# A deep fp32 hybrid on one core: a clamp moved between engines in the local-attention stacks, and the experts stage rewritten

## The chip, the cores and the metric

One core of a Trainium2 chip runs the whole program, in fp32. The metric is the device time of one execution in microseconds; below 0.2% or so, 9 us, two versions can't be told apart. Engines: TensorE (PE, with its weight loads PEld), VectorE (DVE), ScalarE (ACT), GpSimd (POOL) and SyncE (SP), which issues transfers.

## The reference

x is 4 sequences of 512 tokens, 128 wide (16 tiles of 128 tokens). Eight layers run one after another, each as `x = x + layer(layernorm(x))`: a causal attention, a stack of depth 6, an attention over channels, the stack again, a window attention, the experts, a small attention over the sequences, the experts again.

Each of the 6 blocks of a stack is a local attention with 16 heads of 64 and a gated MLP. Query and key are brought to length one, `t / max(norm(t), 1e-12)`, scaled, turned by rotary tables, and attend within windows of 32 tokens and the window before. That length is what the first edit touches: the kernel computes `(sum of squares)^(-1/2)` as exp(-0.5 ln(...)), with a floor under the sum.

The experts: 16 of them (64 wide) in 4 groups, and a shared one of 128.

```
scores = sigmoid(x @ w_gate.T)
group_scores = top_k(scores by group, 2).sum()     # the best 2 of 4 groups stay open
idx = top_k(scores of the open groups, 4)          # 4 experts of 8
w = scores[idx] / (sum + 1e-6)
out = sum over experts of w * (silu(x w1) * (x w3)) w2 + the shared expert
```

All experts are computed for all tokens and weighted, with zero where an expert isn't chosen.

## The kernel before

Engine programs are written by hand, one per engine and stage; each engine runs its list in order, and semaphores make it wait. Between stages all engines meet (a block ends), and `clear_semaphores` and `layernorm` (L59) run in blocks of their own.

**A stack** (`ffn_stack`, L145) takes 24 rounds (6 blocks times 4 sequences) of 4 steps, one tile per step, in a software pipeline: in one step the newest tile is projected and normed (`t.front`), the one before it has its scores made (`t.attend`), the one before that its output (`t.out`, `t.add`); once in four steps comes an MLP, spread over steps k = 3, 0, 1, 2. The functions `step` of VectorE (L498), ScalarE (L566), GpSimd (L407) and TensorE (L696) give each engine's order. The part that the change touches runs twice per step, for the queries (g = 0) and the keys (g = 1):

- TensorE projects (L634), ScalarE squares (L550), VectorE turns (L444, L449) and sums the squares (L455).
- VectorE clamps the 16 sums of a token from below: `norms = max(sum_sq, least)` (L459).
- ScalarE takes Ln (L555) and Exp (L557), in `rnorm`.
- GpSimd adds the two turned parts (L398) and multiplies by the factors (L404); TensorE turns the result in the next step (L644).

After the second clamp VectorE takes the row maximum (L475) and the difference (L478) of the tile before; ScalarE, after its factors and the copy `v_rows` (L616), the exp (L620). At k = 0 the first two gelus of the MLP come next (L563), with a table load before them, then in the next step the copy `oT` (L571). TensorE waits for the first gelu before `gate(m, 2)` (L689), since it uses the same bank, and for `oT` before it turns the queries into the bank that `oT` empties (L644).

**The experts** (`experts`, L1705) begin after a block for the norm and a block that turns all 16 tiles (`transpose_stream`, L803). The block loads 1.8 MB of weights (L1753 to L1756), makes the gate products of all tiles (L1889), one sigmoid (L1870), and on VectorE the routing for all 16 tiles at once (L1796 to L1833): ranks by comparing each with each, 16 x 16 per token. Then 48 chunks of 384 columns, three per tile: TensorE g (L1916) and u (L1919), ScalarE silu (L1881), VectorE the product (L1855), GpSimd the expert weights (L1776), TensorE turns (L1897), VectorE copies (L1840), TensorE multiplies down into the one bank `ps_out` (L1906), VectorE adds the tile to X (L1844). The first down product of a tile waits for the addition of the tile before (`x_added`).

## Time and profile before

| | us |
|---|---|
| median of 3 runs | 4637.52 (4637.48 to 4642.73) |
| the profiled execution | 4634.08 |
| its span, first to last instruction | 4632.4 |
| first stack, with its start and end | about 480 to 2180 |
| second stack | about 2276 to 3976 |
| first experts | 4172.0 to 4363.3 |
| second experts | 4434.2 to 4626.6 |
| DVE, ACT, POOL busy | 3576.8, 2456.7, 2181.3 |

A row of the timeline merges neighbours of one kind (x16); what stands in brackets at its end is how long the engine had been idle, and what ended that. TensorE's clock is given as a share of its full speed. The busy times are shares of a span with very different stages, so they are read by stretch.

### The profile page before, as it was taken

The page shows a single profiled execution, that of the slowest core. Times are in us where ns is not written, and L with a number is a line of the kernel's source. Part 1 is how long each engine was busy: PE and PEld are TensorE (multiplying, and loading weights), DVE is VectorE, ACT ScalarE, POOL GpSimd, SP SyncE. Part 2 cuts the span into 40 slices and gives each one's busy share as a digit, 9 for nine tenths or more (in the row PEclk, how much of TensorE's full clock was granted, in tenths as well). Part 3 has the DMA queues.
Part 4 walks back from the last instruction along what each step waited for, and adds up shares of the span by engine and source line. Part 5 has one row for each costly group of instructions (what it writes and reads, how often), then busy time and mean ns, then how long its engine had stood idle before and what let it go on. Part 6 is the DMA issues. An engine that isn't in the chain of part 4 may idle for free. (4 is left out here: it accounts for less than half of the span.)

```text
span 4632.4 us, 162662 instructions
## 1 busy us (share of the span) xinstructions
PE 4085.0 (88%) x70368; PEld 2727.7 (59%) x70368; DVE 3576.8 (77%) x5200; ACT 2456.7 (53%) x4238; POOL 2181.3 (47%) x1272
## 2 busy tenths in 40 slices
PE   7999599999999999997489999999999999785638
PEld 4555366666666666665256666666666666574426
DVE  5666688988898898886388988898888888455453
ACT  4655356666666666664246666666666665341111
POOL 0000366666666666663066666666666666121202
PEclk9999899999999999998599999999999999797859
DMA  0000233333333334331033343333334333000000
GB/s 28 20 19 20 72 107 107 98 107 104 99 106 105 107 98 111 104 96 45 14 98 102 98 111 107 107 98 103 104 98 109 107 107 84 9 4 16 3 16 10
DMA packets 235819, 353.89 MB, mean 76 GB/s; under 512 B 35968, under 2 KB 117616, under 8 KB 228976
## 3 DMA queue, kind: packets, MB, share of 16 engines
q1 hardware_dynamic: 235120, 343.60, 27.6%
q8 instruction: 558, 9.14, 0.8%
q14 instruction: 141, 1.16, 0.1%
HBM read 141.08 MB, written 1.05 MB: 31 GB/s over the span
## 5 line engine op out<-in xcount | busy, mean ns | idle before, releaser
L398 POOL TENSOR_TENSOR ffn_qk<-ffn_cos_part,ffn_sin_part 128x1024 f32<-128x1024 f32 x384 | 903.9, 2354 | 310.3 <-DVE ffn_sin_part L449 309.4
L404 POOL TENSOR_TENSOR ffn_qk<-ffn_qk,ffn_norms 128x1024 f32<-128x1024 f32 x384 | 730.4, 1902 | 341.9 <-ACT ffn_norms L557 341.9
L634 PE MATMUL ffn_ps_f<-ffn_w_qk,ffn_R 128*128 128x512 f32 x1536 | 751.3, 612 | 25.1 <-POOL ffn_places L391 11.1
L444 DVE TENSOR_TENSOR ffn_cos_part<-ffn_ps_f,all_table 128x1024 f32<-128x1024 f32 x384 | 470.0, 1224 | 220.3 <-ACT ffn_squares L550 214.7
L411 POOL TENSOR_TENSOR ffn_probs<-ffn_probs,ffn_inv_sum 128x1024 f32<-128x1024 f32 x192 | 365.2, 1902 | 571.7 <-DVE ffn_inv_sum L488 571.7
L459 DVE TENSOR_TENSOR ffn_norms<-ffn_sum_sq,ffn_least 128x16 f32<-128x16 f32 x384 | 498.8, 1299 | 13.3
L449 DVE TENSOR_TENSOR ffn_sin_part<-ffn_ps_f,all_table 128x512 f32<-128x512 f32 x768 | 490.5, 680 | 0.0
L550 ACT ACTIVATE ffn_squares<-ffn_ps_f 128x512 f32<-128x512 f32 x768 | 440.4, 597 | 83.1 <-PE ffn_ps_f L634 82.4
L644 PEld LDWEIGHTS ffn_ps_t<-all_ident,ffn_qk 128*128 128x128 f32 x3072 | 345.1, 142 | 214.0 <-issue 214.0
L644 PE MATMUL ffn_ps_t<-all_ident,ffn_qk 128*128 128x128 f32 x3072 | 404.7, 275 | 73.0 <-ACT ffn_oT L571 64.2
L455 DVE TENSOR_REDUCE ffn_sum_sq<-ffn_squares 128x16 f32<-128x1024 f32 x384 | 463.7, 1207 | 0.0
L682 PEld LDWEIGHTS ffn_ps_t<-ffn_probsT,ffn_values 64*64 64x64 f32 x24576 | 376.1, 135 | 145.6 <-issue 106.9
L634 PEld LDWEIGHTS ffn_ps_f<-ffn_w_qk,ffn_R 128*128 128x128 f32 x1536 | 263.5, 191 | 228.2 <-issue 186.4
L682 PE MATMUL ffn_ps_t<-ffn_probsT,ffn_values 64*64 64x32 f32 x24576 | 397.4, 220 | 0.0
L726 PE MATMUL ffn_ps_m<-ffn_oT,ffn_w_o 128*128 128x128 f32 x3072 | 377.6, 276 | 1.0 <-ACT ffn_oT L571 0.8
L639 PE MATMUL ffn_ps_f<-ffn_w_v,ffn_R 128*128 128x512 f32 x768 | 367.2, 601 | 12.1 <-DVE ffn_sin_part L449 12.1
L606 ACT ACTIVATE ffn_probsT<-ffn_ps_t 128x1024 f32<-128x1024 f32 x192 | 195.6, 1019 | 329.4 <-PE ffn_ps_t L671 329.4
L726 PEld LDWEIGHTS ffn_ps_m<-ffn_oT,ffn_w_o 128*128 128x128 f32 x3072 | 361.2, 193 | 3.2 <-ACT ffn_oT L571 3.2
L483 DVE TENSOR_REDUCE ffn_row_sum<-ffn_probs 128x16 f32<-128x1024 f32 x192 | 233.7, 1217 | 140.4 <-ACT ffn_probs L620 140.3
L586 ACT ACTIVATE ffn_kT<-ffn_ps_t 128x1024 f32<-128x1024 f32 x192 | 196.5, 1023 | 243.3 <-PE ffn_ps_t L644 242.8
L663 PE MATMUL ffn_ps_s<-ffn_kT,ffn_qT 64*32 64x64 f32 x24576 | 291.6, 225 | 14.2 <-issue 13.8
L663 PEld LDWEIGHTS ffn_ps_s<-ffn_kT,ffn_qT 64*32 64x32 f32 x24576 | 255.9, 105 | 62.2 <-issue 61.9
(347 smaller groups left out, 6599.9 us busy)
## 6 DMA issues: line engine op xcount, KB each, us to landing
ffn_values<-ffn_v_rows SPq DMA_DIRECT2D x1248, 128.0 KB, 2.4
ffn_w_qk<-in_Wqkv SPq DMA_DIRECT2D x48, 1024.0 KB, 5.3
ffn_values<-ffn_v_rows SPq DMA_DIRECT2D x576, 64.0 KB, 2.0
ffn_w_v<-in_Wqkv SPq DMA_DIRECT2D x48, 512.0 KB, 5.9
ffn_w_o<-in_Wo SPq DMA_DIRECT2D x48, 512.0 KB, 4.6
ffn_w<-in_W SPq DMA_DIRECT2D x48, 341.0 KB
attn_a_w_pair<-in_a_qkv SPq DMA_DIRECT2D x32, 192.0 KB, 2.4
ffn_w<-in_W SPq DMA_DIRECT2D x48, 128.0 KB
```

Source lines behind the costliest of these rows:

```text
L398: pool.tensor_tensor(qk[:, g, :], cos_part[:, :], sin_part[:, :], ALU.add).then_inc(summed, 1)
L404: pool.tensor_tensor(view, view, norms[:, g, :].unsqueeze(2).to_broadcast([P, HEADS, DH]), ALU.mult).then_inc(qk_ready, 1)
L444: dve.tensor_tensor(cos_part[:, :].rearrange("p (h e) -> p h e", e=DH), ps_f[:, :].rearrange("p (h e) -> p h e", e=DH), cos, ALU.mult)
L449: last = dve.tensor_tensor(out[:, :, half, :], src[:, :, 1 - half, :], sin, ALU.mult)
L455: dve.tensor_reduce(sum_sq[:, g, :], squares[:, :, :].rearrange("p b (h e) -> p (b h) e", e=DH), AX.X, ALU.add).then_inc(sumsq_ready, 1)
L459: dve.tensor_tensor(norms[:, g, :], sum_sq[:, g, :], least[:, :], ALU.max).then_inc(clamped, 1)
L550: act.activation(squares[:, c % 2, :], ps_f[:, 512 * (c % 2):512 * (c % 2) + 512], ACT.Square).then_inc(squared, 1)
L634: pe.matmul(ps_f[:, 512 * (c % 2):512 * (c % 2) + 512], R[:, s % B, P * k:P * k + P], w_qk[:, s % 2, 512 * c:512 * c + 512], start=True, s ...
L644: last = pe.transpose(ps_t[:, P * c:P * c + P], qk[:, g, P * c:P * c + P], ident[:, :])
L663: last = pe.matmul(bank[q, h, SEEN * c:SEEN * c + SEEN], qT[rows, c, q], keys, start=False, stop=(c == PAIRS - 1), tile_position=(DH * h, ...
L682: last = pe.matmul(ps_t[DH * h:DH * h + DH, at:at + WINDOW], values[rows, p, w, cols], probsT[rows, h, j, WINDOW * w:WINDOW * w + WINDOW], ...
L726: last = pe.matmul(ps_m[1][:, 0:P], w_o[:, c, :], oT[:, c, :], start=(c == 0), stop=(c == PAIRS - 1))
```

## The change

In the stacks the clamp leaves VectorE. ScalarE gets, ahead of Ln and Exp, a Relu of `sum - 1e-19`, and the Ln adds 1e-19 again as its bias: together the same maximum. `least` shrinks to two columns. The waits move along: the one for `qk_ready` to ScalarE, and VectorE's sum now waits for `clamped` of a step before.

The experts stage is rewritten. `Normed` does norm, turning and copying sequence by sequence inside the experts' block; the copies to `YT` go to ScalarE. The weights are loaded once, in the program's first block, and stay in SBUF for both stages. Routing runs per sequence of four tiles: that of the first before the products begin, that of the others on VectorE between the products of the second and third tile of the sequence before. The top four come from MAX (the eight largest of a row) and MATCH_REPLACE; closed groups get -1, and four columns of padding -2 stand behind the 16. `ps_out` has two banks, `YT` is used in place of the copies `yT`, and the copy `actT` moves from VectorE to ScalarE.

```diff
-        least = new.sb("least", [P, HEADS])
+        least = new.sb("least", [P, 2])
...
-            pool.memset(least[:, :], 1e-19).then_inc(const_ready, 1)
+            pool.memset(least[:, 0:1], 1e-19).then_inc(const_ready, 1)
+            pool.memset(least[:, 1:2], -1e-19).then_inc(const_ready, 1)
...
             def sum_squares(s, k, g):
                 i = TPB * s + k
                 wait(dve, squared, 4 * i + 2 * g + 2)
+                wait(dve, clamped, 2 * i + g - 1)
                 dve.tensor_reduce(sum_sq[:, g, :], squares[:, :, :].rearrange("p b (h e) -> p (b h) e", e=DH),
                                   AX.X, ALU.add).then_inc(sumsq_ready, 1)
-                wait(dve, sumsq_ready, 2 * i + g + 1)
-                wait(dve, qk_ready, 2 * i + g - 1)
-                dve.tensor_tensor(norms[:, g, :], sum_sq[:, g, :], least[:, :], ALU.max).then_inc(clamped, 1)
...
             def rnorm(i, g):
+                wait(act, sumsq_ready, 2 * i + g + 1)
+                wait(act, qk_ready, 2 * i + g - 1)
+                act.activation(norms[:, g, :], sum_sq[:, g, :], ACT.Relu, bias=least[:, 1:2]).then_inc(clamped, 1)
                 wait(act, clamped, 2 * i + g + 1)
-                act.activation(norms[:, g, :], norms[:, g, :], ACT.Ln).then_inc(logged, 1)
+                act.activation(norms[:, g, :], norms[:, g, :], ACT.Ln, bias=least[:, 0:1]).then_inc(logged, 1)
                 wait(act, logged, 2 * i + g + 1)
                 act.activation(norms[:, g, :], norms[:, g, :], ACT.Exp, scale=-0.5).then_inc(rn_ready, 1)
...
+class Normed:
...
+    def vector(self, dve):
+        def measure(b):
...
+        def centre(b):
+            dve.wait_ge(self.rstd_ready, b + 1)
+            for t in range(TPB * b, TPB * b + TPB):
+                dve.tensor_scalar(self.Y[:, slot(t), :], self.X[:, slot(t), :], self.mean_var[:, t, 0:1],
+                                  self.rstd[:, t:t + 1], ALU.subtract, ALU.mult).then_inc(self.centred, 1)
+        measure(0)
+        for b in range(1, B):
+            measure(b)
+            centre(b - 1)
+        centre(B - 1)
+    def scalar(self, act):
+        def factors(b):
+            tiles = slice(TPB * b, TPB * b + TPB)
+            act.wait_ge(self.eps_added, b + 1)
+            act.activation(self.log_var[:, tiles], self.log_var[:, tiles], ACT.Ln).then_inc(self.logged, 1)
+            act.wait_ge(self.logged, b + 1)
+            act.activation(self.rstd[:, tiles], self.log_var[:, tiles], ACT.Exp, scale=-0.5).then_inc(self.rstd_ready, 1)
+        def copy(b):
+            act.wait_ge(self.turned, b + 1)
+            for dst, rows in self.outs(b):
+                act.activation(dst, self.banks[b][rows, :], ACT.Copy).then_inc(self.copied, 1)
+        factors(0)
+        factors(1)
+        for b in range(2, B):
+            factors(b)
+            copy(b - 2)
+        copy(B - 2)
+        copy(B - 1)
+    def tensor(self, pe):
+        for b in range(B):
+            pe.wait_ge(self.centred, TPB * b + TPB)
+            for j in range(TPB):
+                last = pe.transpose(self.banks[b][:, P * j:P * j + P], self.Y[:, slot(TPB * b + j), :], self.ident[:, :])
+            last.then_inc(self.turned, 1)
...
-def experts(nc, tag, X, Y, ident, dram):
+def experts(nc, tag, X, Y, ident, dram, moe):
     LAST = NT * CHUNKS
+    CLOSED, PAD, PICKED = -1.0, -2.0, -3.0
+    w_gate, w_g, w_u, w_d, weights_loaded = moe
...
-        transpose_stream(nc, tag + "_turn", Y, YT, ident)
...
+        allowed = new.sb("allowed", [P, TPB, EXPERTS + TOP_K])
+        top = new.sb("top", [P, TPB, 8])
+        marked = new.sb("marked", [P, TPB, EXPERTS + TOP_K])
+        picked = new.sb("picked", [P, TPB, EXPERTS])
...
-        ps_out = new.ps("ps_out", [P, 512])
-        ps_gate = new.ps("ps_gate", [P, NT * EXPERTS])
...
+        ps_out = [new.ps(f"ps_out{n}", [P, 512]) for n in range(2)]
+        normed = Normed(nc, new, X, Y, ident, [ps_t[0], ps_t[1], ps_out[1], ps_u[1]],
+                        lambda b: [(YT[:, TPB * b:TPB * b + TPB, :].rearrange("p j t -> p (j t)"), slice(0, P))])
...
+            def groups(b):
+                x, y, z, w = (seq(b).rearrange("p t (g k) -> p (t g) k", k=PER_GROUP)[:, :, k]
+                              for k in range(PER_GROUP))
+                dve.tensor_tensor(pairs4[:, 0, :], x, y, ALU.max)
...
+            def open_groups(b):
+                sums = pairs4[:, 4, :].rearrange("p (t g) -> p t g", g=GROUPS)
...
+                link(dve.tensor_scalar(open_[:, :], open_[:, :], float(TOP_GROUPS), None, ALU.is_lt))
...
+                link(dve.tensor_tensor(picked[:, :, :].rearrange(view, k=PER_GROUP), seq(b).rearrange(view, k=PER_GROUP),
+                                       wide, ALU.mult))
+                link(dve.tensor_scalar(open_[:, :], open_[:, :], CLOSED, -CLOSED, ALU.add, ALU.mult))
+                link(dve.tensor_tensor(mine, picked[:, :, :], open_[:, :].rearrange("p (t g) -> p t g", g=GROUPS)
+                                       .unsqueeze(3).to_broadcast([P, TPB, GROUPS, PER_GROUP]), ALU.add))
+            def pick(b):
+                for t in range(TPB):
+                    last = dve.max(top[:, t, :], allowed[:, t, :])
+                link(last)
+                link(dve.memset(top[:, :, TOP_K:8], PAD))
+                for t in range(TPB):
+                    last = dve.match_replace(marked[:, t, :], top[:, t, :], allowed[:, t, :], PICKED)
+                link(last)
+            def weights(b):
+                link(dve.tensor_scalar(picked[:, :, :], marked[:, :, 0:EXPERTS], (PICKED + PAD) / 2, None, ALU.is_lt))
+                link(dve.tensor_tensor(picked[:, :, :], picked[:, :, :], seq(b), ALU.mult))
+                link(dve.tensor_reduce(total[:, :], picked[:, :, :], AX.X, ALU.add))
+                link(dve.tensor_scalar(total[:, :], total[:, :], 1e-6, None, ALU.add))
+                link(dve.reciprocal(total[:, :], total[:, :]))
+                dve.tensor_tensor(combine[:, TPB * b:TPB * b + TPB, 0:EXPERTS], picked[:, :, :],
+                                  total[:, :].unsqueeze(2).to_broadcast([P, TPB, EXPERTS]), ALU.mult).then_inc(combined, 1)
+            def add(i):
+                wait(dve, down_done, CHUNKS * i + CHUNKS)
+                dve.tensor_tensor(X[:, slot(i), :], X[:, slot(i), :], ps_out[i % 2][:, 0:D], ALU.add).then_inc(x_added, 1)
+            normed.vector(dve)
+            groups(0)
+            open_groups(0)
+            pick(0)
+            weights(0)
+            for n in range(LAST):
+                i, c, b = n // CHUNKS, n % CHUNKS, n % 2
+                wait(dve, u_full, n + 1)
+                wait(dve, silu_ready, n + 1)
+                wait(dve, t_full, n - 1)
+                dve.tensor_tensor(act_[:, b, :], silu[:, b, :], ps_u[b][:, 0:CHUNK], ALU.mult).then_inc(act_ready, 1)
+                nxt = i // TPB + 1
+                if nxt < B and i % TPB == 1:
+                    if c == 0:
+                        groups(nxt)
+                    if c == 1:
+                        open_groups(nxt)
+                    if c == 2:
+                        pick(nxt)
+                if nxt < B and i % TPB == 2 and c == 0:
+                    weights(nxt)
+                if c == 2 and i > 0:
+                    add(i - 1)
+            add(NT - 1)
...
-            ranks(allowed[:, :, :], EXPERTS, rank[:, :, :])
...
-                dve.tensor_copy(actT[:, b, :], ps_t[b][:, 0:CHUNK]).then_inc(t_ready, 1)
...
+            def copy_turned(n):
+                wait(act, t_full, n + 1)
+                wait(act, down_done, n - 1)
+                act.activation(actT[:, n % 2, :], ps_t[n % 2][:, 0:CHUNK], ACT.Copy).then_inc(t_ready, 1)
+            for n in range(LAST):
+                wait(act, g_full, n + 1)
+                wait(act, act_ready, n - 1)
+                act.activation(silu[:, n % 2, :], ps_g[n % 2][:, 0:CHUNK], ACT.Silu).then_inc(silu_ready, 1)
+                if n > 0:
+                    copy_turned(n - 1)
+            copy_turned(LAST - 1)
...
+            normed.tensor(pe)
+            pe.wait_ge(weights_loaded, 64)
             for i in range(NT):
-                last = pe.matmul(ps_gate[:, EXPERTS * i:EXPERTS * i + EXPERTS], YT[:, i, :], w_gate[:, :],
+                wait(pe, normed.copied, i // TPB + 1)
...
                 wait(pe, t_ready, n + 1)
                 if c == 0:
-                    wait(pe, x_added, i)
+                    wait(pe, x_added, i - 1)
+                    wait(pe, scored, 1)
...
-def load_stream(nc, x, X, ident, identb):
+def load_stream(nc, dram, X, ident, identb, moe):
...
             sp.wait_ge(loaded, 16 * B)
...
+            sp.dma_start(w_gate[:, :], dram["m_gate"]).then_inc(weights_loaded, 16)
...
+            sp.dma_start(w_d[:, :, :], dram["m_d"].rearrange("(c p) d -> p c d", p=P)).then_inc(weights_loaded, 16)
...
+            if not stage.startswith("moe"):
+                layernorm(nc, stage + "_norm", X, Y)
```

Where the order changes. First ScalarE from the end of step k = 0 of a stack into the next step, as it stands before (`ffn_norms` are the factors, `ffn_hidden` is the gelu's output):

```order
L606 ACTIVATE ffn_probsT<-ffn_ps_t 128x1024
L555 ACTIVATE ffn_norms<-ffn_norms 128x16
L557 ACTIVATE ffn_norms<-ffn_norms 128x16
L616 ACTIVATE ffn_v_rows<-ffn_ps_f 128x1024
L620 ACTIVATE ffn_probs<-ffn_probs 128x1024
L563 ACT_TABLE_LOAD
L563 ACTIVATE ffn_hidden<-ffn_ps_m,ffn_b 128x512 x2
L571 ACTIVATE ffn_oT<-ffn_ps_t 128x2x4x128
```

The same place on ScalarE now:

```order
L609 ACTIVATE ffn_probsT<-ffn_ps_t 128x1024
L556 ACTIVATE ffn_norms<-ffn_sum_sq,ffn_least 128x16
L558 ACTIVATE ffn_norms<-ffn_norms,ffn_least 128x16
L560 ACTIVATE ffn_norms<-ffn_norms 128x16
L619 ACTIVATE ffn_v_rows<-ffn_ps_f 128x1024
L623 ACTIVATE ffn_probs<-ffn_probs 128x1024
L566 ACT_TABLE_LOAD
L566 ACTIVATE ffn_hidden<-ffn_ps_m,ffn_b 128x512 x2
L574 ACTIVATE ffn_oT<-ffn_ps_t 128x2x4x128
```

The Relu stands in front of the Ln; the table load and everything behind it are where they were.

Second VectorE in the experts, before, from the end of the ranks to the first chunks (`moe_act` is the product):

```order
L1815 TENSOR_REDUCE moe_rank<-moe_beats 128x256
L1828 TENSOR_SCALAR moe_rank<-moe_rank 128x256
L1829 TENSOR_TENSOR moe_rank<-moe_rank,moe_scores 128x256
L1830 TENSOR_REDUCE moe_total<-moe_rank 128x16
L1831 TENSOR_SCALAR moe_total<-moe_total 128x16
L1832 RECIPROCAL moe_total<-moe_total 128x16
L1833 TENSOR_TENSOR moe_combine<-moe_rank,moe_total 128x16x16
L1855 TENSOR_TENSOR moe_act<-moe_silu,moe_ps_u 128x384 x2
L1840 COPY moe_actT<-moe_ps_t 128x384
```

VectorE now, in the second and third tile of a sequence (`moe_top`, `moe_marked` and `moe_picked` belong to the new routing):

```order
L1871 TENSOR_REDUCE moe_open<-moe_beats 128x16
L1872 TENSOR_SCALAR moe_open<-moe_open 128x16
L1877 TENSOR_TENSOR moe_picked<-moe_scores,moe_open 128x64
L1879 TENSOR_SCALAR moe_open<-moe_open 128x16
L1880 TENSOR_TENSOR moe_allowed<-moe_picked,moe_open 128x4x16
L1918 TENSOR_TENSOR moe_act<-moe_silu,moe_ps_u 128x384
L1886 MAX moe_top<-moe_allowed 128x8 x4
L1888 MEMSET moe_top 128x4x4
L1890 MATCH_REPLACE moe_marked<-moe_top,moe_allowed 128x20 x4
L1904 TENSOR_TENSOR all_X<-all_X,moe_ps_out 128x128
L1918 TENSOR_TENSOR moe_act<-moe_silu,moe_ps_u 128x384
L1894 TENSOR_SCALAR moe_picked<-moe_marked 128x64
```

What ran once ahead of all products now stands, in part, between the product of one chunk and that of the next, and the copy of `actT` is gone from this engine.

Third ScalarE in the norm of the second experts, before:

```order
L88 ACT_TABLE_LOAD
L88 ACTIVATE moe_norm_rstd<-moe_norm_log_var 128x16
L90 ACT_TABLE_LOAD
L90 ACTIVATE moe_norm_rstd<-moe_norm_rstd 128x16
L61 UNCONDITIONAL_BRANCH
L1867 UNCONDITIONAL_BRANCH
L1870 ACT_TABLE_LOAD
L1870 ACTIVATE moe_scores<-moe_ps_gate 128x256
```

The same norm on ScalarE now, its third and fourth sequence and the copies:

```order
L873 ACT_TABLE_LOAD
L873 ACTIVATE moe_n_log_var<-moe_n_log_var 128x4
L875 ACT_TABLE_LOAD
L875 ACTIVATE moe_n_rstd<-moe_n_log_var 128x4
L880 ACTIVATE moe_YT<-moe_ps_t 128x512
L873 ACT_TABLE_LOAD
L873 ACTIVATE moe_n_log_var<-moe_n_log_var 128x4
L875 ACT_TABLE_LOAD
L875 ACTIVATE moe_n_rstd<-moe_n_log_var 128x4
L880 ACTIVATE moe_YT<-moe_ps_t 128x512
L880 ACTIVATE moe_YT<-moe_ps_out 128x512
L880 ACTIVATE moe_YT<-moe_ps_u 128x512
```

Before there were two table loads in the norm; now there are two per sequence. In the norm of the first experts there are none, before or now.

## Rows read from the trace of the kernel before

**Rows 1.** The page, part 1: busy us, share and instructions of each engine.
```profile
PE 4085.0 (88%) x70368; PEld 2727.7 (59%) x70368; DVE 3576.8 (77%) x5200; ACT 2456.7 (53%) x4238; POOL 2181.3 (47%) x1272
```
**Rows 2.** Busy time by stretch, the two stacks (PE, PEld, DVE, ACT, POOL, clock, DMA).
```profile
480.00:2180.00 1700.00, 1582.19 (x30336) 1044.03 (x30336) 1465.78 (x1769) 1007.50 (x1541) 1027.88 (x535) 0.98 0.37 100
...
2276.00:3976.00 1700.00, 1589.95 (x30355) 1047.33 (x30355) 1463.10 (x1756) 1010.05 (x1547) 1027.95 (x535) 0.98 0.37 99
```
**Rows 3.** Waits of PE from 560 to 2130 us: us in total, times, longest.
```profile
PE ffn_ps_t L644 <- ACT ffn_oT L571: 29.2, 52, 1.1
PE ffn_ps_m L689 <- ACT ffn_hidden L563: 20.2, 22, 1.2
```
**Rows 4.** The same waits of PE from 2356 to 3926 us.
```profile
PE ffn_ps_t L644 <- ACT ffn_oT L571: 29.9, 56, 1.1
PE ffn_ps_m L689 <- ACT ffn_hidden L563: 18.9, 22, 1.2
```
**Rows 5.** Line 459, then the timeline from 1060 us: start, us, engine, instruction [idle before].
```profile
L459 DVE TENSOR_TENSOR ffn_norms<-ffn_sum_sq,ffn_least x384: 646/1304/1829, 522.6 to 3923.0; 128x16 f32<-128x16 f32 x192
...
1060.93 2.35 POOL L398 TENSOR_TENSOR ffn_qk<-ffn_cos_part,ffn_sin_part 128x1024 f32<-128x1024 f32 x1 [0.35 <-DVE ffn_sin_part L449]
...
1062.01 1.30 DVE L459 TENSOR_TENSOR ffn_norms<-ffn_sum_sq,ffn_least 128x16 f32<-128x16 f32 x1
...
1063.35 0.22 ACT L555 ACTIVATE ffn_norms<-ffn_norms 128x16 f32<-128x16 f32 x1 [1.98 <-DVE ffn_norms L459]
...
1065.74 1.06 ACT L620 ACTIVATE ffn_probs<-ffn_probs 128x1024 f32<-128x1024 f32 x1 [0.94 <-DVE ffn_probs L478]
...
1066.81 1.28 ACT L563 ACT_TABLE_LOAD   x1
...
1068.11 1.26 ACT L563 ACTIVATE ffn_hidden<-ffn_ps_m,ffn_b 128x512 f32<-128x512 f32 x2
...
1068.85 1.09 PE L689 MATMUL ffn_ps_m<-ffn_xn,ffn_w 128*85 128x512 f32 x2 [1.20 <-ACT ffn_hidden L563]
...
1070.43 0.74 PE L644 MATMUL ffn_ps_t<-all_ident,ffn_qk 128*128 128x128 f32 x5 [0.49 <-ACT ffn_oT L571]
```
**Rows 6.** Timeline around 1050 us, the change from step 3 to step 0.
```profile
1049.98 1.06 ACT L620 ACTIVATE ffn_probs<-ffn_probs 128x1024 f32<-128x1024 f32 x1 [1.02 <-DVE ffn_probs L478]
...
1050.95 1.01 ACT L571 ACTIVATE ffn_oT<-ffn_ps_t 128x1024 f32<-128x1024 f32 x1
...
1052.10 0.63 PE L644 MATMUL ffn_ps_t<-all_ident,ffn_qk 128*128 128x128 f32 x4 [0.62 <-ACT ffn_oT L571]
```
**Rows 7.** Timeline of both expert stages, from the first statistics to the first product.
```profile
4172.00 3.19 DVE L74 BATCH_NORM_STATS2 moe_norm_stats<-all_X 128x6 f32<-128x128 f32 x16 [1.48 <-PEq L2167]
...
4194.34 7.01 PE L1889 MATMUL moe_ps_gate<-moe_w_gate,moe_YT 128*128 128x16 f32 x32 [9.18 <-DMA moe_w_d<-in_m_d]
...
4231.38 1.01 DVE L1855 TENSOR_TENSOR moe_act<-moe_silu,moe_ps_u 128x384 f32<-128x384 f32 x2
...
4434.22 3.19 DVE L74 BATCH_NORM_STATS2 moe_norm_stats<-all_X 128x6 f32<-128x128 f32 x16 [1.70 <-PEq L2167]
...
4495.11 1.01 DVE L1855 TENSOR_TENSOR moe_act<-moe_silu,moe_ps_u 128x384 f32<-128x384 f32 x2
```
**Rows 8.** Timeline of the first expert stage under way: PE, then POOL.
```profile
4245.67 0.91 PE L1906 MATMUL moe_ps_out<-moe_w_d,moe_actT 128*128 128x128 f32 x6 [1.07 <-DVE all_X L1844]
...
4253.85 0.91 PE L1906 MATMUL moe_ps_out<-moe_w_d,moe_actT 128*128 128x128 f32 x6 [1.07 <-DVE all_X L1844]
...
4248.54 0.83 POOL L1776 TENSOR_TENSOR moe_act<-moe_act,moe_combine 128x384 f32<-128x384 f32 x1 [2.77 <-DVE moe_act L1855]
4250.83 0.83 POOL L1776 TENSOR_TENSOR moe_act<-moe_act,moe_combine 128x384 f32<-128x384 f32 x1 [1.46 <-DVE moe_act L1855]
```
**Rows 9.** Timeline of the old routing: one instruction of 64 columns.
```profile
4202.79 0.22 DVE L1801 TENSOR_TENSOR moe_pairs<-moe_pairs 128x64 f32<-128x64 f32 x1
```
**Rows 10.** Timeline of the queue SP: one issue of expert weights.
```profile
4450.97 0.43 SPq L1756 DMA_DIRECT2D moe_w_d<-in_m_d  x1
```

More of the change, by code:

```diff
@@ L1927, in _ @@
-            run(step)
-            turn(LAST - 1, 1)
-            down(LAST - 2, 1, NT - 1, 0)
-            down(LAST - 1, 2, NT - 1, 1)
+            for n in range(LAST):
+                i, c, b = n // CHUNKS, n % CHUNKS, n % 2
+                wait(pe, silu_ready, n - 1)
+                pe.matmul(ps_g[b][:, 0:CHUNK], YT[:, i, :], w_g[:, CHUNK * c:CHUNK * c + CHUNK],
+                          start=True, stop=True).then_inc(g_full, 1)
+                wait(pe, act_ready, n - 1)
+                pe.matmul(ps_u[b][:, 0:CHUNK], YT[:, i, :], w_u[:, CHUNK * c:CHUNK * c + CHUNK],
+                          start=True, stop=True).then_inc(u_full, 1)
+                if n >= 1:
+                    turn(n - 1)
+                if n >= 2:
+                    down(n - 2)
@@ L2156, in build @@
             elif stage.startswith("moe"):
-                experts(nc, stage, X, Y, ident, dram)
+                experts(nc, stage, X, Y, ident, dram, moe)
             elif stage == "attn_t":
```

235 lines of the change are left out of this document (90 added, 145 removed).

## The prediction

> **What bounds the kernel now.** I read the totals by engine first [rows 1]: TensorE is busy 88% of the span, VectorE 77%. Two views by stretch then show where [rows 2]: in each of the two deep stacks of 1700 us TensorE is busy 1582 and 1590 us, so both are TensorE's, and only its pauses can be won there. In the pauses of TensorE alone, the two lines that matter are 29.2 + 20.2 us in the first stack and 29.9 + 18.9 us in the second [rows 3, 4], 98.2 us together, all waits for ScalarE: for `oT` (L571) and for the gelu (L563). The rest of the idle time of a stack is its filling and draining. The expert stages are another matter: from the first norm instruction to the first gated product of the first one, 59.4 us pass (4172.00 to 4231.38), in the second 60.9 us (4434.22 to 4495.11) [rows 7], and then TensorE is paced by its own work, with one pause per tile [rows 8].
>
> **The stacks: the clamp leaves VectorE.** L459 works on 16 columns and takes 1304 ns in the median, up to 1829, 384 times [rows 5]. It has two inputs in SBUF. In the same rows GpSimd's addition (L398) runs from 1060.93 to 1063.28 and the clamp from 1062.01 to 1063.31: it ends 30 ns after the addition, though it had begun over a microsecond before. So most of its time is waiting for GpSimd to be done.
> The Trainium skill says this too (SBUF — State Buffer, Who interferes with whom): a VectorE instruction with two SBUF inputs and a GpSimd instruction that reads SBUF lock each other out for a whole instruction. The trace agrees, 30 ns after the end.
> It does not follow that 384 x 1.3 = 500 us go: TensorE bounds the stack. What goes is followed from the clamp to TensorE's pauses. Behind the second clamp of a step stand the row maximum and the difference (L475, L478); ScalarE's exp (L620) waits for the difference, and sat idle 0.94 us for it at 1065.74 [rows 5] and 1.02 us at 1049.98 [rows 6]. Behind the exp ScalarE has, once in four steps, a table load of 1.28 us and the gelu of 0.63 us, for which TensorE waited 1.20 us; and in the step before, `oT`, for which it waited 0.62 us. With the clamp gone the difference ends 1.3 us sooner, the exp starts when ScalarE is free, 0.94 and 1.02 us sooner, and both pauses shrink by that: 1.20 to about 0.2, 0.62 to nothing. The pause of 0.49 us behind the gelu [rows 5] stays: it is the second gelu and the copy of `oT` against one TensorE block, all moving together. There are 23 of these in a stack. Sum: 98.2 - 2 x 23 x 0.49 = 75.7 us within reach, less 44 gelu pauses that keep 0.15 to 0.2 us each (7.7): **68 us**. Bounds: nothing (exp turns out late for another reason) and 98.
>
> What it adds: on ScalarE 384 Relus of 16 columns, at the 0.22 us of L555 [rows 5], and a bias column on the logarithm; 0.5 us per step of some 17. The Relu stands where ScalarE sat idle 1.98 us for the clamp (L555, [rows 5]); its input is ready when VectorE's sum is, 1.3 us before the clamp was, so the three instructions end before the old two did, in the second group. In the first group (g = 0) nothing waited for the clamp, and the factors come some 0.3 us later; behind them waits GpSimd's multiplication, whose result TensorE reads in the next step only. The Relu's wait for `qk_ready` is for the step before and met; queued behind it are the Ln, the copies of `probsT` and `v_rows` and the exp. No table load comes with the Relu: the order of ScalarE has the same ones, before the gelu and after it. VectorE's new wait (`clamped`) is for the step before too; behind it stand L475 and L478.
> The Trainium skill speaks against this edit (ScalarE: Activation LUTs, Rules for kernel authors): relu and max belong on VectorE, which is faster per element. By that rule the stack would lose ScalarE time, 384 x 0.22 = 84 us of it, and win none, 68 us less than my sum. The rows say otherwise, 1304 ns there against 220 here, since 16 columns are all fixed time and lock.
>
> **Experts, up to the first product.** Before, the chain is norm, turning, then TensorE idle 9.18 us for weights from DRAM, 7.01 us of gate products, sigmoid, and VectorE's routing of all 16 tiles [rows 7]. TensorE had done the turning at 4194.34 - 9.18 = 4185.16, 13.2 us after the start. The new stage moves norm, turning and copies into one block, sequence by sequence, so about 10.5 us (bounds 9.5, the VectorE work alone, and the old 13.2). Weights lie in SBUF: 0. Gates 7.0, sigmoid 0.4. Routing of one sequence of four tiles before the first product: 33 instructions (9 for the pairs, 9 to open groups, 9 for picking with its four MAX and four MATCH_REPLACE, 6 for weights), each on a quarter of the columns or less, at the 0.22 us of L1801 [rows 9]: 7.3 us. MAX and MATCH_REPLACE are in no row; from below 0.15 us, from above the 4.42 us of the old rank instructions is absurd for 20 columns, so 0.5: 6.7 to 9.5 us, and I stay with 7.3. Together 25.2, and 0.3 for hand-overs: 25.5. Saved in the first stage: 59.4 - 25.5 = **33.9 us**.
> In the second, the order shows eight table loads in the norm where two were. The first hides behind the statistics; after 1.3 us come seven of 1.28 us [rows 5] and eight activations of 0.22, 10.7 us, a copy of 0.6, then the last sequence's centring and turning, 2.3: 14.9 instead of 10.5. To the first product 14.9 + 7.0 + 0.4 + 7.3 = 29.6; saved 60.9 - 29.6 = **31.3 us**.
>
> **Experts, per tile.** The row of L1906 shows a pause of 1.07 us at 4245.67 and again at 4253.85, 8.18 us apart [rows 8]: the first down product waits for the addition out of the only bank. The chunks between come every 2.29 us (4248.54, 4250.83), TensorE without pause; three are 6.87. A second bank makes that wait one for the tile before the last, so 8.18 - 6.87 = 1.31 us goes, 15 times in each stage: **39.3 us**. ScalarE takes over the copy of `actT`: two short instructions per 2.29 us, so hidden.
> Against this stands the routing of the next three sequences on VectorE, in four chunks of TensorE's stream: 7.3 us of it, four products of 0.5 and an addition of 0.3 make 9.6 us where 4 x 2.29 = 9.16 are to be had. Most of it has two inputs in SBUF, and GpSimd weights 0.83 us in each chunk [rows 8], as L398 did against L459: three chunks times 0.83 more, 12.1 us. The overrun is 2.9 us; some of it fits between the product and TensorE's use of it. I take 2.3 us, six times: **14 us lost** (bounds 0 and 6 x 8 = 48, if MAX and its kin are slow as well).
> **Loading** issues four transfers more before the first stage, 0.43 us each on SP [rows 10]: **1.7 us lost**. They land behind the first norm.
>
> Sum: 68 + 33.9 + 31.3 + 39.3 - 14 - 1.7 = 156.8 us. The profiled execution took 4634.08 us (span 4632.4), so 4477.3; the median of the runs is 3.4 us above it: **4481 us**.
>
> **Rivals.** (a) The stacks win nothing: exp was late, but what TensorE waits for is set by something else, such as `v_rows` before the exp, or pauses come back elsewhere. For it: TensorE is already busy 93%. Against: the idle time before the exp names the difference. Then 4481 + 68 = 4549 us. (b) The interleaved routing holds the experts' stream: 48 instead of 14, and half a stage's gain with it if every locked instruction takes 0.8: 4481 + 34 = 4515 us. (c) The stacks win all of TensorE's named pauses, 98 instead of 68, and the routing hides wholly: 4481 - 30 - 14 = 4437 us. (d) Slower: the clock. TensorE had 0.98 granted in both stacks [rows 2] with its pauses. If denser work lowers it, the 3172 us of its work there stretch: at 0.90 by 3172 x (0.98/0.90 - 1) = 282 us, 4763 us; it decides from 0.934 on, where it eats the 157. For it, only that pauses vanish; against it, steps without any pause ran as fast as the others.
>
> **Numbers.** Forecast 0.70, (a) 0.10, (b) 0.09, (c) 0.09, (d) 0.02. Range 4440 to 4530: it takes in (b), (c) nearly, and half of what lies between the forecast and (a). What a measurement can tell from no change is about 0.2%, 9 us: faster 0.96, same 0.02, slower 0.02.
>
> **What would show it.** In the stacks: no clamp on VectorE, ScalarE's idle time before the exp near nothing, TensorE's wait for the gelu near 5 us per stack instead of 20, for `oT` near 11 instead of 29, and the distance of four steps 1.6 us shorter. In the experts: the first product 25 and 30 us after the first statistics, tiles 6.9 us apart except where a sequence is routed. Wrong, if VectorE's sum or something in ScalarE's queue ahead of the Relu sets the exp, or if the tiles stay at 8 us.

## The result, and the profile after

The changed kernel takes **4429.01 us** in the median of four runs (4424.48 to 4436.57), beside 4637.5 us for the kernel before (4634.16 to 4642.73): a ratio of 0.9551, 95% interval 0.9534 to 0.9568. The forecast was 4481 us with a range of 4440 to 4530; the time lies below the range. The direction was right, the gain of 208.5 us a third larger than the 156.8 us of the sum. The profiled execution took 4424.48 us, its span 4422.8 us.

The page of the changed kernel, part 1 (busy us, share of the span and instructions of each engine), against [rows 1]:

```profile
PE 4047.5 (92%) x70368; PEld 2719.7 (61%) x70368; DVE 3022.9 (68%) x4958; ACT 2664.0 (60%) x4712; POOL 2177.5 (49%) x1276
```

VectorE has lost 554 us of busy time, ScalarE gained 207, and TensorE's pauses have shrunk. To see where, I cut both traces at the first norm statistics of each stage and took the lengths, in us:

| stage | before | after | difference | forecast |
|---|---|---|---|---|
| ahead of the first stage (loading) | 9.15 | 11.21 | +2.1 | +1.7 |
| first attention (not edited) | 472.0 | 475.6 | +3.6 | 0 |
| first deep stack | 1700.75 | 1648.38 | -52.4 | -34 |
| second deep stack | 1686.18 | 1634.71 | -51.5 | -34 |
| window attention (not edited) | 194.91 | 186.21 | -8.7 | 0 |
| first experts | 192.81 | 140.14 | -52.7 | -46.5 |
| second experts | 198.18 | 147.77 | -50.4 | -43.9 |

The two stages left out differ by 0.2 us or less. Busy time by stretch of the changed kernel, its two stacks from start to end (PE, PEld, DVE, ACT, POOL, granted clock), against [rows 2]:

```profile
486.80:2135.18 1648.38, 1571.76 (x30336) 1044.46 (x30336) 1217.91 (x1578) 1084.02 (x1733) 1026.13 (x536) 0.98 0.39 103
2244.38:3879.09 1634.71, 1571.08 (x30336) 1044.41 (x30336) 1209.85 (x1553) 1082.88 (x1733) 1026.10 (x536) 0.99 0.39 103
```

TensorE's work is nearly what it was (1571.8 us, from 1582.2), the clock too; of the 52 us of the first stack some 41 were idle time in the rows and 10 busy time. TensorE's waits in the first stack, 560 to 2060 us (us in total, times, longest), against [rows 3]:

```profile
PE ffn_ps_t L647 <- ACT ffn_oT L574: 10.8, 22, 0.5
PE ffn_ps_s L666 <- issue: 3.3, 9, 0.6
```

The wait for the gelu (20.2 us, 22 times) no longer stands in the list, and that for `oT` fell from 29.2 to 10.8 us: what is left is the 0.49 us, once in four steps, of which the forecast said that it would stay. The list leaves out pauses up to 0.15 us, and the gelu's are just that: L692 starts at 1053.65, where the product before it ran from 1051.53 for 1.98 us, 0.14 to 0.15 us idle, 22 times. The forecast had kept 0.15 to 0.2 us each. Named pauses shrank by 38.6 us in the list, the stack by 52.4.

The link between the clamp and these pauses was ScalarE's wait for VectorE's difference before the exp. The same view for ScalarE, before (560 to 2130 us) and after (560 to 2060 us):

```profile
ACT ffn_probs L620 <- DVE ffn_probs L478: 80.3, 89, 1.0
```
```profile
ACT ffn_probs L623 <- DVE ffn_probs L477: 14.5, 26, 0.6
```

So the exp waited for the difference in most steps, and now does in little over a quarter of them and for less. The distance of four steps, from one pair of centring products to the next:

```profile
1027.83 1.02 PE L746 MATMUL ffn_ps_m<-ffn_R,ffn_centre 128*128 128x512 f32 x2
...
1093.12 1.02 PE L746 MATMUL ffn_ps_m<-ffn_R,ffn_centre 128*128 128x512 f32 x2
```

It is 65.29 us here, where the kernel before had 67.32 to 67.36 almost everywhere. In the changed kernel it goes from 65.1 to 66.1, but for the first period of the first stack (67.3) and the shorter last one of each stack.

The experts, timeline (start, us, engine, instruction), first stage and then second, against [rows 7]:

```profile
4065.30 0.87 DVE L848 BATCH_NORM_STATS2 moe_n_stats<-all_X 128x6 f32<-128x128 f32 x4 [1.47 <-PEq L2241]
...
4075.48 6.85 PE L1959 MATMUL moe_ps_out<-all_m_gate,moe_YT 128*128 128x16 f32 x32
...
4088.92 1.01 DVE L1918 TENSOR_TENSOR moe_act<-moe_silu,moe_ps_u 128x384 f32<-128x384 f32 x2
...
4275.03 0.87 DVE L848 BATCH_NORM_STATS2 moe_n_stats<-all_X 128x6 f32<-128x128 f32 x4 [1.68 <-PEq L2241]
...
4303.29 1.01 DVE L1918 TENSOR_TENSOR moe_act<-moe_silu,moe_ps_u 128x384 f32<-128x384 f32 x2
```

The first gated product comes 23.6 us after the first statistics, and 28.3 in the second stage; 25.5 and 29.6 were forecast. Under way, the additions out of the output banks show the spacing of the tiles:

```profile
4104.87 0.29 DVE L1904 TENSOR_TENSOR all_X<-all_X,moe_ps_out 128x128 f32<-128x128 f32 x1
...
4109.98 0.28 DVE L1904 TENSOR_TENSOR all_X<-all_X,moe_ps_out 128x128 f32<-128x128 f32 x1
...
4116.85 0.28 DVE L1904 TENSOR_TENSOR all_X<-all_X,moe_ps_out 128x128 f32<-128x128 f32 x1
...
4123.72 0.28 DVE L1904 TENSOR_TENSOR all_X<-all_X,moe_ps_out 128x128 f32<-128x128 f32 x1
```

6.87 us from tile to tile, instead of 8.18. The addition of the tile in which a sequence is routed comes late, and the next is back almost in step (9.23 and then 5.11 us, together 0.6 more than twice 6.87).

**A part of the difference between two single traces is chance.** The window attention isn't edited, but took 194.91 us before and 186.21 after. Its rows of before, of after, and of the last experiment but one below, `e10`:

```profile
3977.09:4172.00 194.91, 159.05 (x4792) 129.99 (x4792) 98.79 (x235) 78.06 (x109) 41.17 (x84) 0.82 0.02 5
```
```profile
3879.09:4065.30 186.21, 147.56 (x4792) 121.68 (x4792) 98.78 (x235) 77.84 (x109) 41.23 (x85) 0.88 0.02 5
```
```profile
3877.91:4060.00 182.09, 143.76 (x4792) 118.91 (x4792) 98.83 (x236) 78.04 (x110) 41.34 (x85) 0.90 0.02 5
```

VectorE's and ScalarE's work is the same; TensorE's falls as the granted clock rises from 0.82 to 0.90. Over all runs of this study this stage took 182 to 195 us and the first attention 472 to 483, with no order by kernel. The first attention doesn't follow its clock in the same way: 472.0 us at 0.98 before, 475.6 at 0.99 after. So I compare the edited stages one by one, where the same code comes back within 1.5 us in the expert stages and 5 us in a stack.

### The profile page after: what moved, and what is told of

It reads as the page before. It is cut to its first block and busy times, and to the rows that moved or that the text cites. A ratio compares the mean times of both kernels' runs of the same rounds, so it can differ in the third digit from the quotient of the medians.

```text
span 4422.8 us, 163253 instructions
## 1 busy us (share of the span) xinstructions
PE 4047.5 (92%) x70368; PEld 2719.7 (61%) x70368; DVE 3022.9 (68%) x4958; ACT 2664.0 (60%) x4712; POOL 2177.5 (49%) x1276
## 3 DMA queue, kind: packets, MB, share of 16 engines
HBM read 139.30 MB, written 1.05 MB: 32 GB/s over the span
## 5 line engine op out<-in xcount | busy, mean ns | idle before, releaser
L549 ACT ACTIVATE ffn_squares<-ffn_ps_f 128x512 f32<-128x512 f32 x768 | 451.4, 598 | 104.1 <-PE ffn_ps_f L637 103.5
## 6 DMA issues: line engine op xcount, KB each, us to landing
attn_a_w_pair<-in_a_qkv SPq DMA_DIRECT2D x32, 192.0 KB, 2.4
```

The lines of the kernel that those rows point to most:

```text
L549: act.activation(squares[:, c % 2, :], ps_f[:, 512 * (c % 2):512 * (c % 2) + 512], ACT.Square).then_inc(squared, 1)
```

## The experiments

Each is the changed kernel with one edit. The ratio is to the kernel before, with its 95% interval; the difference to the changed kernel is worked out from the two ratios times 4637.5 us (uncertain by some 11 us), and beside it from the traces: the two stacks (3283.1 us in the changed kernel) and the two expert stages (139.1 and 148.7 us, the medians over the seven traces whose experts are the changed kernel's).

| run | ratio (interval) | by ratio | stacks | experts |
|---|---|---|---|---|
| e1 clamp back on VectorE | 0.9780 (0.9764 to 0.9797) | +106 | +110.0 | 0 |
| e2 the same, one input | 0.9776 (0.9759 to 0.9792) | +104 | +101.9 | 0 |
| e5 the same, by a reduce | 0.9562 (0.9541 to 0.9584) | +5 | +2.3 | 0 |
| e3 no clamp | 0.9555 (0.9537 to 0.9572) | +2 | 0.0 | 0 |
| e6 first group's clamp on VectorE | 0.9563 (0.9543 to 0.9583) | +6 | +4.1 | 0 |
| e9 second group's on VectorE | 0.9714 (0.9692 to 0.9735) | +76 | +81.0 | 0 |
| e4 routing all ahead | 0.9613 (0.9595 to 0.9631) | +29 | +2 | +33.1 |
| e7 one output bank | 0.9653 (0.9636 to 0.9671) | +47 | 0 | +44.5 |
| e11 weights loaded again | 0.9539 (0.9522 to 0.9556) | -6 | +1 | 0 |
| e8 one table set | 0.9525 (0.9507 to 0.9543) | -12 | +2 | -4.5 |
| e10 e8 and gates split | 0.9514 (0.9494 to 0.9533) | -17 | 0 | -15.2 |

**e1: the stacks' share.**

```diff
+                dve.tensor_tensor(norms[:, g, :], sum_sq[:, g, :], least[:, :], ALU.max).then_inc(clamped, 1)
...
-                act.activation(norms[:, g, :], sum_sq[:, g, :], ACT.Relu, bias=least[:, 1:2]).then_inc(clamped, 1)
```

> The changed kernel with the clamp of the stacks put back on VectorE, with its two inputs in SBUF; the experts stay rewritten. It prices the stacks' share of the gain by itself. Theory A (the forecast: only the pauses that TensorE's rows named can be won): 68 us slower than the changed kernel, 4492. Theory B (the two traces: steps lose more than the pauses say, and the filling of each stack was held by VectorE too): the deep stacks take 1701 and 1686 us again instead of 1648 and 1635, 104 us slower, 4528. If the window stage before the first experts goes from 186 back to 195 us as well, that follows from the stacks and not from the experts, and it comes to 4537.

The stacks took 1703.23 and 1689.86 us: theory B. The clamp alone is half of the gain, 104 to 110 us. Theory B's further 9 us did not come: the window stage took 192.0 us here and 182 to 192 with the clamp on ScalarE, so its 8.7 us follow from neither part.

**e2: is it the second SBUF input?**

```diff
+                dve.tensor_scalar(norms[:, g, :], sum_sq[:, g, :], 1e-19, None, ALU.max).then_inc(clamped, 1)
```

> The clamp again on VectorE, but as an operation on one SBUF input and an immediate. It tells whether the lock or the engine was the cost. Lock theory: only an instruction with two SBUF inputs waits for GpSimd, so this clamp takes about 0.2 us instead of 1.3, and the stacks stay near 1648 and 1635 us: within 15 us of the changed kernel. Rival (every instruction of VectorE in that place is late, or the one-input form is locked too): it takes over 1 us, the stacks go back to 1701 and 1686, and the kernel is about 104 us slower.

The rival held. One line of this kernel, by duration (min, median, max in ns), and then two rows of its timeline:

```profile
L460 DVE TENSOR_SCALAR ffn_norms<-ffn_sum_sq x384: 646/1305/1834, 531.2 to 3927.4; 128x16 f32<-128x16 f32 x192
```
```profile
1063.26 2.35 POOL L399 TENSOR_TENSOR ffn_qk<-ffn_cos_part,ffn_sin_part 128x1024 f32<-128x1024 f32 x1
1064.28 1.36 DVE L460 TENSOR_SCALAR ffn_norms<-ffn_sum_sq 128x16 f32<-128x16 f32 x1
```

The clamp ends at 1065.64, again 30 ns after GpSimd's addition at 1065.61. One input doesn't free it. That left the lock and the engine both open.

**e5: a form that isn't locked.**

```diff
+                dve.tensor_reduce(norms[:, g, :], sum_sq[:, g, :, :], AX.X, ALU.max).then_inc(clamped, 1)
```

(`sum_sq` has a second column that holds 1e-19.)

> The clamp on VectorE once more, in a third form: a tensor_reduce with max over pairs of (sum of squares, 1e-19), one SBUF input of 32 elements. The run before showed that an operation on one input and an immediate waits for GpSimd like the one with two inputs (646, 1305 and 1834 ns). In the traces the reduce of the squares (1.21 us for 1024 elements) runs beside GpSimd without being held. Lock theory: the clamp by reduce takes under 0.3 us, and the kernel is within 10 us of the changed one, 4420 to 4440. Rival (the engine or the place in its order is what costs): about 106 us slower, 4535.

The same line of this kernel, and two rows of the timeline:

```profile
L460 DVE TENSOR_REDUCE ffn_norms<-ffn_sum_sq x384: 185/186/188, 534.6 to 3833.1; 128x16 f32<-128x32 f32 x192
```
```profile
1065.67 2.36 POOL L399 TENSOR_TENSOR ffn_qk<-ffn_cos_part,ffn_sin_part 128x1024 f32<-128x1024 f32 x1 [3.48 <-DVE ffn_sin_part L450]
1066.76 0.18 DVE L460 TENSOR_REDUCE ffn_norms<-ffn_sum_sq 128x16 f32<-128x32 f32 x1
```

It runs in the middle of GpSimd's addition in 186 ns, never more than 188, and the stacks are within 2.3 us of the changed kernel's. So the lock was the cost and not the engine: the change moves the clamp away from VectorE, but what it gains is that the clamp no longer waits for GpSimd.
The Trainium skill (SBUF — State Buffer, Who interferes with whom) lists both cases beyond the two-input one that I had used: an operation of tensor and scalar may enter a mode that uses both ports and then contends, and a reduce never does on this chip. The runs agree, with 1305 and 186 ns. By that page e2's result was to be expected; the forecast would have been the same.

**e3: does the Relu cost anything?**

```diff
-                act.activation(norms[:, g, :], sum_sq[:, g, :], ACT.Relu, bias=least[:, 1:2]).then_inc(clamped, 1)
-                wait(act, clamped, 2 * i + g + 1)
-                act.activation(norms[:, g, :], norms[:, g, :], ACT.Ln, bias=least[:, 0:1]).then_inc(logged, 1)
+                act.activation(norms[:, g, :], sum_sq[:, g, :], ACT.Ln, bias=least[:, 0:1]).then_inc(logged, 1)
```

> The Relu left out: the logarithm reads VectorE's sum and adds its bias of 1e-19, so that a sum of squares never gives ln 0. It takes 384 x 0.30 = 115 us off ScalarE and one hand-over off the chain from the sum to the exp of the factors. Theory A (what is left of TensorE's pauses, 10.8 us in a stack, is set by gelu and oT further on in ScalarE's order and stays): within 5 us of the changed kernel. Theory B (ScalarE's own work ahead of these pauses sets them): up to 2 x 10.8 = 22 us faster.

Theory A: 1647.36 and 1635.74 us, together what the changed kernel took, 3283.1 us. 384 instructions of 0.30 us went off ScalarE and nothing followed. The 10.8 us of a stack that are left are not set by ScalarE's work up to the factors.

**e6 and e9: which of the two clamps?**

```diff
+                if g == 0:
+                    dve.tensor_tensor(norms[:, g, :], sum_sq[:, g, :], floor[:, :], ALU.max).then_inc(clamped, 1)
```

(e9 has `g == 1`. The other group keeps its Relu.)

> Only the clamp of a step's first group (g = 0) goes back to VectorE, with two inputs; that of the second stays on ScalarE. Theory A (the forecast: nothing waits for the first clamp): no slower than the changed kernel, within 10 us. Theory B (it holds VectorE's queue for 1.3 us, and the second group's rotation, sum and clamp stand behind it): 20 to 60 us slower, above all in the filling of each stack, where VectorE has no slack.

> The other half: only the clamp of the second group (g = 1) on VectorE. Theory A: this is the whole of what the stacks won, 106 us slower than the changed kernel (the forecast's sum for it was 68). Theory B (both groups share it): 50 to 90 us, and the two halves together give the 106 us.

e6: theory A, 4.1 us by the stacks and 6 by the ratio, within what can be told. With the second clamp on ScalarE nothing waits for the first one, as the forecast said. e9: 76 to 81 us, most of the 104 to 110 and in theory B's range, but not for its reason, since the first half costs nearly nothing. The halves don't add up: 17 to 25 us show only with both clamps on VectorE (by the stacks, against e2 and e1), and no run shows why. TensorE's waits in e9's first stack:

```profile
PE ffn_ps_m L704 <- ACT ffn_hidden L578: 21.9, 22, 1.2
PE ffn_ps_t L659 <- ACT ffn_oT L586: 19.6, 47, 1.1
```

The gelu wait is back in full. Four steps take 66.62 to 66.65 us in most periods, but 68.27 to 68.29 in six near the start of the first stack, longer than with both clamps on VectorE. No run shows what picks between the two rhythms.

Both runs bear on the filling of a stack as well. The first centring products stand 154.7 us after the stage's start in the kernel before, 147.0 after the change; in the second stack 143.7 and 132.9. With only the first clamp on VectorE (e6) it is 147.2 and 134.0, with only the second (e9) 156.7 and 144.1. My first reading was that VectorE had been full there. A stretch of 100 us of the filling of the first stack, 60 us from its start, in the kernel before, in the changed one, in e6 and in e9 (PE, PEld, DVE, ACT, POOL, clock):

```profile
541.15:641.15 100.00, 85.86 (x1779) 58.01 (x1763) 87.22 (x99) 52.86 (x86) 65.55 (x32) 0.98 0.39 107
```
```profile
546.80:646.80 100.00, 94.08 (x2016) 64.56 (x2015) 78.37 (x95) 67.61 (x113) 72.83 (x36) 1.00 0.42 114
```
```profile
551.43:651.43 100.00, 93.94 (x2014) 64.19 (x2013) 87.41 (x102) 64.99 (x106) 73.00 (x36) 1.00 0.40 114
```
```profile
553.99:653.99 100.00, 86.49 (x1845) 57.62 (x1844) 80.02 (x93) 56.31 (x95) 64.67 (x32) 0.98 0.39 110
```

e6 has VectorE as busy as before (87.4 us) and TensorE at 93.9; e9 has VectorE at 80.0 and TensorE at 86.5. It isn't VectorE's load but the second clamp. That it acts there through row maximum, difference and exp, as under way, fits the order of the engines, but I didn't follow that chain through the filling.

**e4: routing ahead instead of between.**

```diff
-            groups(0)
-            open_groups(0)
-            pick(0)
-            weights(0)
+            for b in range(B):
+                groups(b)
+                open_groups(b)
+                pick(b)
+                weights(b)
```

(and nothing of it in the loop over chunks.)

> All four sequences routed before the first gated product, nothing of the routing between the products. Three more routings of 6.2 us each stand ahead of the first product of each expert stage, 37 us, and what the interleaving costs is saved. Theory A (the forecast: 14 us lost by interleaving): 23 us slower than the changed kernel. Theory B (the additions' spacing in the trace, 0.6 us lost for a routed sequence, 1.2 us in a stage): 34 to 37 us slower, with the additions 6.87 us apart throughout.

A sequence's routing takes 6.15 us (the last instructions of each are 6.15 us apart), and the first product comes 18.5 us later. The stages took 155.47 and 165.39 us, 16.4 and 16.7 more than the medians. So the interleaving costs 18.5 less 16.5, about 2 us in a stage: 4 us, not the 14 of the forecast. The changed kernel's own spacing says the same: three routed sequences times the 0.6 us above. The 33.1 us by the stages lie just below theory B's 34 to 37, and far from theory A's 23. By the ratio alone (+29, uncertain by 11) the two theories couldn't be told apart.

**e7: one output bank.**

```diff
-                dve.tensor_tensor(X[:, slot(i), :], X[:, slot(i), :], ps_out[i % 2][:, 0:D], ALU.add).then_inc(x_added, 1)
+                dve.tensor_tensor(X[:, slot(i), :], X[:, slot(i), :], ps_out[1][:, 0:D], ALU.add).then_inc(x_added, 1)
...
-                    wait(pe, x_added, i - 1)
+                    wait(pe, x_added, i)
```

> The experts with one output bank again: the first down product of a tile waits for the addition of the tile before. The pause of the kernel before, 1.31 us in a tile, comes back 15 times in each stage: 39 us slower than the changed kernel, tiles 8.18 us apart. Rival: the pause is taken up beside the routing of the next sequence and by ScalarE's copy now standing where VectorE's stood; then less than 30 us.

44.5 us by the stages, more than either theory had, and in other places. Two additions of a plain tile in e7:

```profile
4118.23 0.28 DVE L1904 TENSOR_TENSOR all_X<-all_X,moe_ps_out 128x128 f32<-128x128 f32 x1
...
4125.90 0.28 DVE L1904 TENSOR_TENSOR all_X<-all_X,moe_ps_out 128x128 f32<-128x128 f32 x1
```

7.67 us, so the bank is worth 0.80 of the 1.31 us in a plain tile. The other 0.51 us are not the bank's; the change also took the copy of `actT` off VectorE, which fits, but I didn't run that alone. Where a sequence is routed, the single bank costs far more: 9.2 to 10.7 and 10.0 us where the changed kernel has 5.11 and 9.23. The second bank is also what lets the routing stand between the products.

**e11: the weights.**

```diff
+        @block.sync
+        def _(sp):
+            sp.dma_start(w_gate[:, :], dram["m_gate"]).then_inc(weights_loaded, 16)
+            sp.dma_start(w_g[:, :], dram["m_g"]).then_inc(weights_loaded, 16)
...
```

(in the experts' block, and not ahead of the first stage.)

> The experts' weights are loaded again in each stage, at its start, in the same block as the norm. Theory A (the forecast: weights on chip save the 9.18 us that TensorE waited for them before): 9 us slower in each stage, less 1.7 at the start, 16 us slower. Theory B (the wait came from issuing the loads behind the norm's block; issued with it, they land beside its 10 us): the first product comes at most 2 us later, and the kernel is within 4 us of the changed one.

Theory B. The first product comes 23.6 us after the first statistics, as with weights that stay, the stages took 139.09 and 148.67 us, and the stretch ahead of the first stage is 9.17 us again. Keeping the weights on chip gains nothing and costs 2 us; with norm and loading in one block the 9.18 us that TensorE waited before [rows 7] are gone without it.

**e8 and e10: towards a better version.**

```diff
+        act.preload_act_table_set("natural_log_exp_and_others")
         factors(0)
         factors(1)
```
```diff
+            normed.tensor(pe, 0, B - 1)
+            gates(0, TPB, ps_g[0])
+            normed.tensor(pe, B - 1, B)
+            gates(TPB, NT, ps_out[0])
```

(the first diff is in both, the second in e10 only, where the sigmoid is in two parts as well.)

> The expert stages ask once, ahead of their norm, for the table set that holds both ln and exp; six loads of 1.28 us go from ScalarE's order. In the trace of the changed kernel the second expert stage has seven such loads on the chain from the statistics to the last centring, and its first product comes 29.9 us after its first statistics, 23.6 in the first expert stage. Theory A: the loads are the whole difference, and the second stage comes down to about 24 us: 6 us faster than the changed kernel, the second stage 142 instead of 148 us. Rival: only its last loads are on the path, or VectorE's work takes their place: 2 to 3 us.

> As the run before, and the gate products in two parts: those of the first sequence before the turning of the last, so that the first sequence's scores are there when VectorE has centred its last tile, and its routing (6.2 us) runs beside the gate products of the other three sequences (5.1 us) and the first gated products. Theory A: the first product comes 6 us sooner in each stage, 12 us for both and 6 for the tables: 18 us faster than the changed kernel, about 4411. Rival: TensorE's 32 gate matmuls, each split by hand-overs and a second sigmoid, and the stream behind them set the first product, and less than half of it is won: 4420 and more.

e8: the second expert stage's first product comes at 23.65 us instead of 28.3, as in the first stage, and the stage takes 144.49 us: 4.2 us, between theory and rival. Theory A's 6 came from a wrong subtraction, 29.9 being the first turned product and 23.6 the first gated one; the loads were the whole difference, and it was 4.6. e10: 133.96 and 138.64 us, near theory A's 18 us in all. The first product of the second stage in e10:

```profile
4263.56 0.87 DVE L848 BATCH_NORM_STATS2 moe_n_stats<-all_X 128x6 f32<-128x128 f32 x4 [1.68 <-PEq L2252]
...
4277.32 0.22 ACT L1941 ACTIVATE moe_scores<-moe_ps_g 128x64 f32<-128x64 f32 x1
...
4283.73 0.54 DVE L1919 TENSOR_TENSOR moe_act<-moe_silu,moe_ps_u 128x384 f32<-128x384 f32 x1
```

20.2 us, in both stages: 3.5 us sooner than with the tables alone, not theory A's 6. The first expert stage, where tables played no part, is 5.1 us shorter by itself; no run shows where the rest beyond the 3.5 comes from. With 4411.08 us in the median (4403.91 to 4420.87) e10 is ahead of both kernels: 15.2 us by its expert stages, 17 by the ratio, though the intervals of e10 (up to 0.9533) and of the changed kernel (from 0.9534) all but touch.

## Why the prediction was right in kind and wrong in size

The term that failed is **the stacks' 68 us: 104 by the trace, 106 to 110 by e1.** That is 36 of the 52 us that were missing. The mechanism held where it was tested: the clamp waits for GpSimd (e1, e2, e5), most of its cost is the second group's (e6, e9), the exp's wait for the difference fell from 80.3 to 14.5 us and with it TensorE's for gelu and `oT`, the 0.49 us stay, and the Relu is hidden (e3), although it takes 0.30 us and not 0.22. Two sizes were wrong.

1. "The rest of the idle time of a stack is its filling and draining", and so out of reach. The filling was held by the second clamp as well (e6, e9): 7.7 and 10.8 us, 18.5 in both stacks, that the bound of 98 could not contain. The named pauses were read from 560 us on, but the filling's idle time was left to no term.
2. From the first centring products to the last the stacks lost 46.2 and 40.6 us, 86.8 together, where 68 were said. The period fell by 1.9 us in the mean, up to 2.2, not 1.55. Compared piece by piece, one period of each trace gives 0.81 us at the `oT` pause, where the row showed 0.62 us of idle time [rows 6], 1.05 at the gelu, as forecast, and 0.33 at a turning of a later step, before which the rows leave only 0.14 us, too little to be printed as idle; 0.16 us are given back further on, which makes 2.03. TensorE's ends are modelled, so its rows understate its pauses; a distance between two starts of the same instruction does not. The forecast's own test, "1.6 us shorter", was already missed by the first pair of rows above.

The end of the first stack got 1.5 us longer, which makes up the sum: 18.5 + 86.8 - 1.5 = 103.8.

**The interleaved routing: 14 us forecast, 4 measured** (e4). The lock is there, but at a smaller price. These are the instructions of one routing that it held in the changed kernel:

```profile
4098.23 0.82 DVE L1855 TENSOR_TENSOR moe_pairs<-moe_scores 128x16 f32<-128x16 f32 x1
...
4100.86 0.75 DVE L1868 TENSOR_TENSOR moe_ties<-moe_ties,moe_lower 128x64 f32<-128x64 f32 x1
...
4106.28 0.42 DVE L1897 TENSOR_SCALAR moe_total<-moe_total 128x4 f32<-128x4 f32 x1
```

They end 0.05, 0.08 and 0.02 us after GpSimd's instructions beside them, which end at 4099.00, 4101.53 and 4106.68. Unheld, the same lines take 0.18, 0.22 and 0.17 us ahead of the first product, so the lock adds 1.4 us to a routing; the forecast had 0.83 in each of three chunks, 2.5 us. A routing is 6.15 us and not 7.3, too. The four chunks with the routing together take 0.6 us more than they do without it, where 2.3 were said: VectorE idles some 1.5 us per chunk otherwise. e7 shows what the second bank does for it.

**Up to the first product: 33.9 and 31.3 us forecast, 35.8 and 32.6 measured.** The pieces: gates 6.85 (7.0 said), routing 6.2 (7.3 said; four MAX take 0.42 us together, a MATCH_REPLACE with the loading of its values 0.24), statistics to gates 10.2 (10.5). The weights' term gave the right sum for the wrong reason, which is luck (e11).

**Per tile: 1.31 us, 8.18 to 6.87, as forecast**, but 0.80 of it is the bank's (e7). **Loading: 1.7 forecast, 2.1 measured.**

**Rivals.** Of (c), 4437 us, the experts' half (the routing hides) came true nearly, and its stacks' half, 98, was still too small; it was the nearest of all. The range ended at 4440, 3 us short of it, and it in turn held only the pauses that were named. (a) and (b) fell. (d) fell too: the granted clock in the stacks is 0.98 and 0.99 with fewer pauses.

What is not explained by an edit: 5 us net of unedited stages between the two traces. The window attention's 8.7 us go with its granted clock, the first attention's 3.6 the other way do not. The experts gained 103.1 us, 12.6 more than forecast, 10 of them the routing's.

## What to carry to other kernels

When a short instruction of VectorE takes a microsecond, lay its end beside GpSimd's: if they agree, change its form before its engine. Here a reduce did what moving to ScalarE did. Measure a periodic stage by the distance between starts of the same instruction, not by the sum of its named pauses, and ask of a stage's filling whether the same chain holds it, since a gain there stands in no steady period. And before paying for weights kept on chip, see whether their loads could be issued in the block that holds the norm.

## What the runs showed of the hardware

- A tensor-scalar maximum of 16 columns with one SBUF input waits for GpSimd exactly as one with two inputs does: 646, 1305, 1834 ns (e2) against 648, 1305, 1830 (e1). A reduce of 32 elements in the same place takes 185 to 188 ns (e5).
- On ScalarE a bias operand costs about 0.09 us for 16 columns. Lines of the changed kernel, and of e5 for the logarithm without bias:

```profile
L556 ACT ACTIVATE ffn_norms<-ffn_sum_sq,ffn_least x384: 296/299/309, 531.9 to 3827.5; 128x16 f32<-128x16 f32 x192
L558 ACT ACTIVATE ffn_norms<-ffn_norms,ffn_least x384: 307/308/310, 532.2 to 3827.9; 128x16 f32<-128x16 f32 x192
L560 ACT ACTIVATE ffn_norms<-ffn_norms x384: 215/216/218, 532.6 to 3828.2; 128x16 f32<-128x16 f32 x192
```
```profile
L557 ACT ACTIVATE ffn_norms<-ffn_norms x384: 204/208/217, 537.8 to 3834.7; 128x16 f32<-128x16 f32 x192
```

- The same unedited stage of 4792 products took 182 to 195 us, with a mean granted clock of 0.90 to 0.82.
